# Gated cross-attention with routed experts: the bias folds and the x normalisation of the opening on VectorE, the first bias column on TensorE

## The chip, the cores and the metric

The program runs on one core of a Trainium2 chip. That core has a matrix engine (TensorE, PE in the profile, with its weight loads as PEld), VectorE (DVE), ScalarE (ACT), GpSimd (POOL) and SyncE (SP), which here only issues transfers. Each engine runs its own list of instructions in order and waits on semaphores for the others. The metric is the device time of one execution in microseconds, the median over runs.

## The reference

Two stages over x and ctx, each 8 x 512 x 512 in float32, with eight 512 x 512 weight matrices and eight experts of 512 x 512:

```python
xn = _layernorm(x)                                  # over the last axis, eps 1e-5
Q_char = xn @ Wq_c.T + bq_c;   K_sub = ctx @ Wk_s.T + bk_s;   V_sub = ctx @ Wv_s.T + bv_s
char2sub = softmax(Q_char @ K_sub.T / sqrt(512)) @ V_sub
Q_sub = ctx @ Wq_s.T + bq_s;   K_char = xn @ Wk_c.T + bk_c;   V_char = xn @ Wv_c.T + bv_c
sub2char = softmax(Q_sub @ K_char.T / sqrt(512)) @ V_char
gate = sigmoid([char2sub, sub2char] @ Wg.T + bg)
x1 = x + tanh(g_xattn) * (gate * char2sub + (1 - gate) * sub2char)
h = _layernorm(x1);  p = softmax(h @ router_w + router_b)     # 8 experts
out = x1 + tanh(g_ffn) * max(p) * (h @ expert_w[argmax(p)] + expert_b[argmax(p)])
```

## The kernel before

**Numbers.** Each float32 operand of a product is kept as two parts, HI (rounded) and LO (what is left), and a product is three passes, HI x HI, HI x LO, LO x HI. ScalarE writes HI as a copy into the `arena`, VectorE subtracts it from the source and writes LO. `product` (L154) is twelve matmuls of 128 x 128 on 128 x 512 for one tile of 128 rows, four blocks of the contraction by three passes.

**The fold of weights.** Queries and keys are never made apart. `weights_part` (L192) computes one matrix per direction (d = 0 char to sub, d = 1 sub to char), the product of the query and the key weights; scores are then the (normalised) rows times that matrix (q_pair, steps Q), times the other side's rows (steps S). The bias of the queries enters as a row and a constant, that of the keys as a column: `u_row`, `u_const` (added to the scores' maxima through a dot product of every row, steps XD and CD) and `c_col` (added when ScalarE reads the queries out of PSUM, L1178). Each comes from a sum over the four row blocks of a raw weight matrix, each block multiplied by a column of the bias vector (this is the fold proper), and a small product on TensorE that sums over the partitions (steps FOLD0 to FOLD2).

**Steps.** One list of step names sets the order on all engines; each engine walks it and runs its own part of each step. A name is a kind, a direction where there is one, and an index. The opening's list is `opening_steps` (L180), the first batch's is in `steps_of_a_batch` (L496, names at L521); batches 1 to 6 run in a loop and the last one apart, then the experts. The kinds that the text speaks of:

- W00 to W03 and W10 to W13: HI and LO of the first and second pair of raw query and key weights, block by block. AC, AD: the first direction's matrix on TensorE, by blocks. AE00 to AE03: its HI and LO out of PSUM. A10 to A13, AE10 to AE13: the same for the second matrix.
- XS, XN, XT of batch 0: statistics of a 128-row tile of x on VectorE (L1372, L1373), `deviation` on GpSimd (three operations on 128 x 1: L1490 to L1492), the normalised rows on ScalarE (L1241), transposes on TensorE (L1035) with HI and LO (L1304). B transposes the bias vectors into columns, BC makes their products.
- ACC00 to ACC03: the first direction's column fold on VectorE (L404 a product, L407 products with a sum). SC: the other folds; ScalarE multiplies a block by its bias column (L295) into one of three buffers, GpSimd adds it to the sum (L361).
- FOLD0: c_col of direction 0 (four one-column products of the summed block, L476). FOLD1: u_const and u_row of direction 0 (L479, L480). FOLD2: all three of direction 1. VectorE copies each out (L421 to L424) and counts `fold_read`.
- CT: HI and LO of the transposed context. WT: HI and LO of the late weights, the two value matrices (WV_S, WV_C) and the two halves of the gate's (WG_C, WG_S), four blocks each, in the order of `LATE`. V: the values. S: scores and exponentials. PT: transposes of the probabilities. U: the probabilities times the values.

**Places and transfers.** SyncE's list (L948 to L973) loads the first weights and x, the second pair, context rows, small vectors, then the late weights and the transposed context. Late weights go raw into the LO half of their own slot, except WV_S, whose slot holds the second pair's query weights until A13 is done: its four blocks land in rows borrowed from later steps (`late_rows`, L649: two of x_tile, normed and diff; 15.67 to 17.56 us), and the first residual loads wait for their splits. WG_C waits for `folded_col`, WG_S for the context's splits, WV_C for the second matrix. GpSimd fills a buffer with a constant once FOLD2's turn comes (L365), from which ScalarE issues five transfers that fill the token lists in DRAM.

## Time and profile before

| what | us |
|---|---|
| runs | 1146.42, 1145.25, 1148.66 (median 1146.42) |
| profiled execution | 1147.86 |
| its span (first to last instruction) | 1146.1 |
| TensorE busy | 1126.0 (98%) |
| VectorE busy | 708.2 (62%) |
| ScalarE busy | 460.8 (40%) |
| GpSimd busy | 209.8 (18%) |
| chain that ended last: TensorE | 88% |

Times in the rows are from the start of the span. A busy time is the sum of the intervals in which an engine works; matmuls overlap their neighbours, so a row of matmuls can end after the next one has started. The clock that the chip granted to TensorE over the run is 0.995 of the full one, 2.4 GHz; where it is 0.50, TensorE runs at 1.2 GHz.

### The profile page before, as it was taken

Reading aid. Unit: us, or ns where it says so; the run is one execution under the profiler, and the core shown is the slowest. Engines: PE = TensorE matmul, PEld = TensorE weight load, DVE = VectorE, ACT = ScalarE, POOL = GpSimd, SP = SyncE. Lnnn points to the kernel's source line nnn. Section 1 sums busy time; section 2 is a strip of 40 time slices with the busy share of each in tenths; the row PEclk is TensorE's granted clock in tenths of the full one; section 3 lists DMA queues with packets and bytes.
Section 4 is the critical chain, followed back from the end, with each engine's and each line's share of the span. In section 5 each row is a group of like instructions: output and inputs, shape, how many; then the busy total and the mean of one; then the engine's idle time right before and its main releaser. Section 6 shows DMA issues by size and latency. Waiting matters only on the chain.

```text
span 1146.1 us, 17654 instructions
## 1 busy us (share of the span) xinstructions
PE 1126.0 (98%) x5741; PEld 925.1 (81%) x5741; DVE 708.2 (62%) x1494; ACT 460.8 (40%) x815; POOL 209.8 (18%) x339
## 2 busy tenths in 40 slices
PE   8899999999999999999999999999999999999998
PEld 7678888888888888888888888888888888877776
DVE  6666646565656655764566456646565658689655
ACT  5544423342344324432444134423342345554332
POOL 2400101020102100110011011101020101257664
PEclk9999999999999999999999999999999999999999
DMA  8142102021202120212121211113020312677683
GB/s 282 58 168 74 38 28 102 19 68 28 101 22 73 27 101 9 78 35 64 46 58 37 64 64 33 61 27 101 18 67 0 138 47 78 204 250 216 201 263 106
DMA packets 63523, 99.01 MB, mean 86 GB/s; under 512 B 20506, under 2 KB 21046, under 8 KB 63480
## 3 DMA queue, kind: packets, MB, share of 16 engines
q1 hardware_dynamic: 53312, 72.64, 20.8%
q0 software_dynamic: 7264, 19.20, 5.0%
q10 hardware_dynamic: 2904, 6.63, 1.6%
q8 instruction: 23, 0.38, 0.1%
q14 instruction: 20, 0.16, 0.0%
HBM read 71.15 MB, written 29.12 MB: 87 GB/s over the span
## 4 chain that ended last, share of the span: by engine, by line
PE 88%; issue 3%; SPq 2%; POOL 2%; DVE 2%; DMA 2%; ACT 1%; POOLq 0%; ACTq 0%; DVEq 0%
PE mm L161 59%; PE u L1083 15%; PE tr L1035 6%; PE u L161 4%; PE tr L161 1%; SPq L1612 1%; PE tr L1130 1%; DMA in_tile<-x_rows,u_row 1%; SPq L1613 1%; POOL slot_as_f L361 1%; PE mm L1863 1%; POOL out L1692 1%; DMA pairs_as_f<-in_x 0%; DMA probs<-in_L_ffn_expert_b 0%; DVE slot_as_f L1839 0%
## 5 line engine op out<-in xcount | busy, mean ns | idle before, releaser
L161 PE MATMUL mm<-arena 128*128 128x512 f32 x1536 | 376.1, 397 | 3.4 <-DVE arena L1304 3.4
L161 PEld LDWEIGHTS mm<-arena 128*128 128x128 f32 x1536 | 285.4, 189 | 61.4 <-issue 2.3
L1083 PE MATMUL u<-arena 128*128 128x512 f32 x768 | 189.6, 397 | 0.0
L161 PE MATMUL mm<-arena,q_pair 128*128 128x512 f32 x768 | 179.7, 391 | 0.9 <-ACT probs L1187 0.9
L161 PEld LDWEIGHTS mm<-arena,q_pair 128*128 128x128 f32 x768 | 143.0, 188 | 30.4 <-ACT probs L1187 1.3
L1083 PEld LDWEIGHTS u<-arena 128*128 128x128 f32 x768 | 140.1, 188 | 28.0 <-DVE arena L429 0.4
L1304 DVE TENSOR_TENSOR arena<-mm,arena 128x512 fp32r<-128x512 f32 x65 | 44.9, 691 | 86.5 <-ACT arena L1182 85.1
L1178 ACT ACTIVATE q_pair<-mm,c_col 128x512 fp32r<-128x512 f32 x64 | 44.2, 690 | 125.2 <-PE mm L161 120.7
L1305 DVE SCALAR_TENSOR_TENSOR q_pair<-mm,c_col,q_pair 128x512 fp32r<-128x512 f32 x64 | 48.0, 750 | 68.9 <-ACT q_pair L1178 67.3
L1182 ACT ACTIVATE arena<-mm 128x512 fp32r<-128x512 f32 x64 | 38.4, 599 | 125.2 <-PE mm L161 125.2
L161 PE MATMUL mm<-c2s_pair,arena 128*128 128x512 f32 x360 | 87.1, 391 | 0.0
L1187 ACT ACTIVATE probs<-mm,neg_top 128x512 f32<-128x512 f32 x64 | 44.3, 692 | 105.3 <-DVE neg_top L1331 105.3
L161 PE MATMUL mm<-q_pair,arena 128*128 128x512 f32 x360 | 86.4, 389 | 0.0
L161 PE MATMUL u<-arena,q_pair 128*128 x312 | 77.9, 399 | 2.0 <-DVE q_pair L1824 2.0
L1490 POOL TENSOR_SCALAR mv_x<-mv_x 128x1 f32<-128x1 f32 x28 | 12.6, 450 | 363.6 <-DVE mv_x L1373 363.6
L161 PEld LDWEIGHTS mm<-q_pair,arena 128*128 128x128 f32 x360 | 67.6, 188 | 14.0
L161 PEld LDWEIGHTS mm<-c2s_pair,arena 128*128 128x128 f32 x360 | 67.1, 188 | 13.6
L1304 DVE TENSOR_TENSOR arena<-tr,arena 128x512 fp32r<-128x512 f32 x95 | 63.9, 685 | 20.2 <-ACT arena L1191 16.4
L1327 DVE TENSOR_REDUCE mx<-mm 128x1 f32<-128x512 f32 x64 | 44.2, 691 | 50.9 <-PE mm L161 50.8
L1490 POOL TENSOR_SCALAR stats<-stats 128x1 f32<-128x1 f32 x32 | 7.9, 247 | 351.8 <-DVE stats L1405 351.5
L161 PEld LDWEIGHTS u<-arena,q_pair 128*128 128x128 f32 x312 | 56.8, 188 | 13.5 <-issue 2.4
L1214 ACT ACTIVATE probs<-mm,bg_half 128x512 f32<-128x512 f32 x30 | 20.7, 691 | 115.7 <-PE mm L161 115.7
(227 smaller groups left out, 1517.8 us busy)
## 6 DMA issues: line engine op xcount, KB each, us to landing
slot_as_f<-in_ctx_by_columns SPq DMA_DIRECT2D x8, 1024.0 KB, 5.6
in_tile<-in_ctx SPq DMA_DIRECT2D x31, 256.0 KB, 2.6
x_tile<-in_x SPq DMA_DIRECT2D x29, 256.0 KB, 2.7
x_rows<-x_tile SPq DMA_DIRECT2D x29, 256.0 KB, 2.1
in_tile<-in_x SPq DMA_DIRECT2D x28, 256.0 KB, 2.7
x_rows_early<-x_tile SPq DMA_DIRECT2D x28, 256.0 KB, 2.3
probs<-in_L_ffn_expert_b SPq DMA_DIRECT2D x21, 256.0 KB, 5.0
slot_as_f<-in_L_ffn_expert_w SPq DMA_DIRECT2D x4, 1024.0 KB, 5.6
```

Of the source, the lines that this page charges most:

```text
L161: last = pe.matmul(bank, lhsT(a, c), rhs(b, c), start=start and n == 0, stop=stop and n == C * len(PASSES) - 1)
L361: pool.tensor_tensor(folded[d][i], folded[d][i], scaled[n % SCALED], ALU.add).then_inc(folded_up, 1)
L1035: last = pe.transpose(bank[:, tile(n)], block_of(n), ident[:])
L1083: last = pe.matmul(u_bank[m][:], v_pair[:, i % 2, a, tile(m)], pt_pair[:, i % 2, p], start=i == 0 and n == 0, stop=i == T - 1 and n == 2)
L1178: act.activation(q_pair[:, HI, i], bank[:], ACT.Identity, bias=c_col[:, d, i:i + 1]).then_inc(q_hi, 1)
L1182: act.activation(v_pair[:, i % 2, HI], bank[:], ACT.Copy).then_inc(v_hi, 1)
L1187: act.activation(probs[:, i], bank[:], ACT.Exp, bias=neg_top[:, d, i:i + 1], scale=SCALE, accum_out=p_sum[:, d, i:i + 1]).then_inc(exp_don ...
L1214: act.activation(probs[:, i], bank[:], ACT.Tanh, bias=bg_half[:, i:i + 1], scale=0.5).then_inc(tanh_done, 1)
L1304: return dve.tensor_tensor(to, bank, f32(hi), ALU.subtract)
L1305: return dve.scalar_tensor_tensor(to, bank, bias, f32(hi), ALU.add, ALU.subtract)
L1327: then(dve.reduce_max(mx[:, d, i:i + 1], bank[:], axis=AX))
L1490: then(pool.tensor_scalar(rstd, var, EPS, None, ALU.add))
```

## The change

The sums over row blocks leave ScalarE and GpSimd: VectorE does all of them, a product for the first block and products with a sum for the others, behind the splits of the second weights (SC). FOLD0 has no sum any more: TensorE multiplies each raw block by its bias column and accumulates over the four blocks, and the step moves from behind Q00 to ahead of it, into `mm_bank[0]`; Q00 waits until VectorE has copied the column out. FOLD1 moves behind A11, FOLD2 behind A13, both into transposes' banks.

The x tiles of batch 0 are normalised by VectorE (subtract the mean, multiply), which also adds epsilon; GpSimd keeps the power only. The second pair's query weights take the slot of the first pair's, so WV_S is free from the start: the value weights land there at once, LATE begins with them, and their eight splits stand before and within the scores, ScalarE's half (WH) and VectorE's half (WL) placed apart, as for the second matrix (AH, AL). The raw context columns of batch 0 go to the slot PAIRS, the fourth context tile to `normed`, the fill buffer to `x1_tile`, and it is filled behind the fourth power; the transfers of the lists are issued at WT4 to WT8, after V00. The first residual loads wait for those transfers.

```diff
-LATE = (WG_C, WV_S, WV_C, WG_S)
+LATE = (WV_S, WV_C, WG_C, WG_S)
...
-               XN3 XT2 XT3 AE02 AE03 ACC02 ACC03 W10 BC0"""
+               XT2 XT3 FOLD0 AE01 AE02 AE03 W10 BC0"""
...
-    bank, b_bank, row_bank = k.u_bank, k.mm_bank[0], k.mm_bank[0]
-    column_bank = (k.u_bank[3], k.mm_bank[1], k.mm_bank[1])
+    bank, b_bank, row_bank = k.u_bank, k.mm_bank[0], k.tr_bank[0]
+    column_bank = (k.mm_bank[0], k.tr_bank[1], k.tr_bank[1])
...
-    pair = [[arena[:, WG_S], arena[:, PAIRS]], [arena[:, WV_S], arena[:, WV_C]]]
+    pair = [[arena[:, WG_S], arena[:, PAIRS]], [arena[:, WG_S], arena[:, WV_C]]]
...
-            elif kind == "SC":
-                for n in range(d + 1):
-                    if i == 0 and n == 0 and d == 0:
-                        act.wait_ge(b_ready, 1)
-                    to = folded[d][n]
-                    if i > 0:
-                        to = scaled[added[0] % SCALED]
-                        if added[0] >= SCALED:
-                            act.wait_ge(folded_up, added[0] - SCALED + 1)
-                        added[0] += 1
-                    act.activation(to, raw[d][n][:, i], ACT.Copy, scale=column(d, n, i)).then_inc(scaled_up, 1)
...
-            if kind == "SC" and c > 0:
-                for i in range(d + 1):
-                    n = added[0]
-                    if d == 0:
-                        pool.wait_ge(scaled_up, c + 1)
-                    else:
-                        pool.wait_ge(scaled_up, C + 2 * c + i + 1)
-                    if c > 1:
-                        pool.wait_ge(folded_up, n - d)
-                    pool.tensor_tensor(folded[d][i], folded[d][i], scaled[n % SCALED], ALU.add).then_inc(folded_up, 1)
-                    added[0] += 1
-            elif kind == "FOLD" and c == 2:
-                pool.wait_ge(group_mm, C)
+            if kind == "FOLD" and c == 2:
                 pool.memset(fill_i, N).then_inc(filled, 1)
...
-            elif kind == "ACC":
-                dve.wait_ge(raw_loaded[i], 32)
-                if i == 0:
-                    dve.wait_ge(b_ready, 1)
-                    ins = dve.tensor_scalar(folded[0][1], raw[0][1][:, i], column(0, 1, i), None, ALU.mult)
-                else:
-                    dve.wait_ge(folded_col, i)
-                    ins = dve.scalar_tensor_tensor(folded[0][1], raw[0][1][:, i], column(0, 1, i), folded[0][1],
-                                                   ALU.mult, ALU.add)
-                ins.then_inc(folded_col, 1)
+            elif kind == "SC":
+                for n in range(d + 1):
+                    if i == 0:
+                        ins = dve.tensor_scalar(folded[d][n], raw[d][n][:, i], column(d, n, i), None, ALU.mult)
+                    else:
+                        dve.wait_ge(folded_up, folded_so_far(d, n, i - 1))
+                        ins = dve.scalar_tensor_tensor(folded[d][n], raw[d][n][:, i], column(d, n, i), folded[d][n],
+                                                       ALU.mult, ALU.add)
+                    ins.then_inc(folded_up, 1)
...
                 if i == 0:
-                    pe.wait_ge(folded_col, C)
-                    pe.wait_ge(group_lo, C)
+                    pe.wait_ge(b_ready, 1)
+                    for m in range(C):
+                        for c in range(C):
+                            last = pe.matmul(column_bank[0][:, m:m + 1], raw[0][1][:, c, m * P:(m + 1) * P],
+                                             column(0, 1, c), start=c == 0, stop=c == C - 1)
                 else:
-                    pe.wait_ge(folded_up, (C - 1, 3 * (C - 1))[i - 1])
+                    at = i - 1
+                    pe.wait_ge(folded_up, folded_so_far(at, at, C - 1))
                     pe.wait_ge(fold_read, i)
-                at = i // 2
-                if i != 1:
-                    for m in range(C):
-                        last = pe.matmul(column_bank[i][:, m:m + 1], folded[at][1][:, m * P:(m + 1) * P], ones[:, 0:1],
-                                         start=True, stop=True)
-                if i != 0:
+                    if at == 1:
+                        for m in range(C):
+                            pe.matmul(column_bank[i][:, m:m + 1], folded[1][1][:, m * P:(m + 1) * P], ones[:, 0:1],
+                                      start=True, stop=True)
                     pe.matmul(column_bank[i][:, C:C + 1], ones, b_const[:, at:at + 1], start=True, stop=True)
                     last = pe.matmul(row_bank[:], ones, folded[at][0], start=True, stop=True)
                 last.then_inc(fold_mm, 1)
...
-        names = """Q00 FOLD0 W11 SM0 Q01 W12 W13 Q02 SC00 SC01 SC02 Q03 SC03 WT0 A10 SC10 FOLD1 SC11 WT1 SC12 SC13 XD0
...
+        names = """Q00 W11 SM0 Q01 W12 Q02 W13 SC00 SC01 Q03 SC02 SC03 A10 SC10 WT0 A11 SC11 SC12 FOLD1 SC13 XD0 CT0 A12
...
-    late_rows = (x1_tile[:, 0], x1_tile[:, 1], normed[:], diff[:])
...
+                        if here == 0:
+                            pe.wait_ge(weights.fold_read, 1)
...
-                        pe.wait_ge(wt_lo, C * (d + 2))
+                        pe.wait_ge(wt_lo, C * (d + 1))
...
-                    dve.bn_aggr(x_stat_of(bb, i)[:, 0:2], bn_x[:]).then_inc(x_stats, 1)
+                    aggregated = dve.bn_aggr(x_stat_of(bb, i)[:, 0:2], bn_x[:])
+                    if here_first and rel == 0:
+                        then(aggregated)
+                        var, rstd = (x_stat_of(bb, i)[:, n:n + 1] for n in (1, 2))
+                        dve.tensor_scalar(rstd, var, EPS, None, ALU.add).then_inc(x_stats, 1)
+                    else:
+                        aggregated.then_inc(x_stats, 1)
                     dve.wait_ge(x_stats, per_batch(bb, i))
+                elif kind == "XN" and here_first and rel == 0:
+                    dve.wait_ge(x_scaled, per_batch(bb, i))
+                    rows, stat = x_of(bb, i), x_stat_of(bb, i)
+                    dve.tensor_scalar(rows, rows, stat[:, 0:1], stat[:, 2:3], ALU.subtract,
+                                      ALU.mult).then_inc(x_normed, 1)
...
-        sp.wait_ge(wt_lo, C * (LATE.index(WV_S) + 1))
+        sp.wait_ge(weights.drams_filled, 16 * FILLS)
...
-                    deviation(x_stat_of(bb, i)).then_inc(x_scaled, 1)
+                    stat = x_stat_of(bb, i)
+                    if isinstance(bb, int) and bb == 0:
+                        pool.tensor_tensor(stat[:, 2:3], stat[:, 2:3], minus_half[:], ALU.pow).then_inc(x_scaled, 1)
+                    else:
+                        deviation(stat).then_inc(x_scaled, 1)
```

The line numbers of the changed kernel are its own: `product` stands at L162 there, FOLD0 at L444, the transposes at L1000, FOLD2's column at L452, the bias rows at L454 and L455. TensorE's list from the last two transposes of x to the first scores, before:

```order
L1035 MATMUL tr<-ident,pairs_as_f 128x128 x4
L1035 MATMUL mm<-ident,pairs_as_f 128x128 x4
L161 MATMUL mm<-arena 128x512 x12
L476 MATMUL u<-slot_as_f 128x1 x4
L161 MATMUL mm<-arena 128x512 x36
L161 MATMUL u<-arena 128x512 x12
L479 MATMUL mm<-slot_as_f 128x1
L480 MATMUL mm<-slot_as_f 128x512
L161 MATMUL u<-arena 128x512 x24
L476 MATMUL mm<-slot_as_f 128x1 x4
L479 MATMUL mm<-slot_as_f 128x1
L480 MATMUL mm<-slot_as_f 128x512
```

The same place of the changed kernel, on TensorE:

```order
L1000 MATMUL tr<-ident,pairs_as_f 128x128 x4
L1000 MATMUL mm<-ident,pairs_as_f 128x128 x4
L444 MATMUL mm<-slot_as_f 128x1 x16
L162 MATMUL mm<-arena 128x512 x48
L162 MATMUL u<-arena 128x512 x24
L454 MATMUL tr<-slot_as_f 128x1
L455 MATMUL tr<-slot_as_f 128x512
L162 MATMUL u<-arena 128x512 x24
L452 MATMUL tr<-slot_as_f 128x1 x4
L454 MATMUL tr<-slot_as_f 128x1
L455 MATMUL tr<-slot_as_f 128x512
L162 MATMUL mm<-arena,q_pair 128x512 x48
```

FOLD0 has sixteen products instead of four and stands ahead of the 48 matmuls of Q00 to Q03; FOLD1 comes after two of the A products instead of one, FOLD2 after all four. VectorE's list behind the fourth statistics of x, before (L404 and L407 are the column fold, `tr` and `mm` the transposed x, L429 the first matrix):

```order
L1373 BN_AGGR slot_as_f<-bn_x 128x2
L404 TENSOR_SCALAR slot_as_f<-slot_as_f 128x512
L1304 TENSOR_TENSOR arena<-tr,arena 128x4x128
L407 SCALAR_TENSOR_TENSOR slot_as_f<-slot_as_f 128x512
L1304 TENSOR_TENSOR arena<-tr,arena 128x4x128
L429 TENSOR_TENSOR arena<-u,arena 128x512 x2
L1304 TENSOR_TENSOR arena<-tr,arena 128x4x128
L1304 TENSOR_TENSOR arena<-mm,arena 128x4x128
L429 TENSOR_TENSOR arena<-u,arena 128x512 x2
L407 SCALAR_TENSOR_TENSOR slot_as_f<-slot_as_f 128x512 x2
```

And in the changed kernel, where L1336 adds epsilon, L1343 normalises, L1265 is the half of the transposed x, L404 that of the first matrix and L396 copies FOLD0's column:

```order
L1332 BN_AGGR slot_as_f<-bn_x 128x2
L1336 TENSOR_SCALAR slot_as_f<-slot_as_f 128x1
L1265 TENSOR_TENSOR arena<-tr,arena 128x4x128
L1343 TENSOR_SCALAR pairs_as_f<-pairs_as_f,slot_as_f 128x512
L1265 TENSOR_TENSOR arena<-tr,arena 128x4x128
L1343 TENSOR_SCALAR pairs_as_f<-pairs_as_f,slot_as_f 128x512
L404 TENSOR_TENSOR arena<-u,arena 128x512
L1265 TENSOR_TENSOR arena<-tr,arena 128x4x128
L1265 TENSOR_TENSOR arena<-mm,arena 128x4x128
L396 COPY c_col<-mm 128x4
L404 TENSOR_TENSOR arena<-u,arena 128x512 x3
```

The column fold is gone, two normalisations stand between the halves, and the copy of the column stands ahead of three of the first matrix's halves. Further on, VectorE's list of the changed kernel around the queries' LO (L1266) holds the folds (L379, L382), with the last split of the second weights (L388) ahead and FOLD1's copies (L398, L399) among them:

```order
L388 TENSOR_TENSOR arena<-slot_as_f,arena 128x512 x2
L379 TENSOR_SCALAR slot_as_f<-slot_as_f 128x512
L382 SCALAR_TENSOR_TENSOR slot_as_f<-slot_as_f 128x512
L1266 SCALAR_TENSOR_TENSOR q_pair<-mm,c_col,q_pair 128x512
L382 SCALAR_TENSOR_TENSOR slot_as_f<-slot_as_f 128x512 x2
L379 TENSOR_SCALAR slot_as_f<-slot_as_f 128x512 x2
L1265 TENSOR_TENSOR arena<-slot_as_f,arena 128x512
L382 SCALAR_TENSOR_TENSOR slot_as_f<-slot_as_f 128x512 x4
L398 TENSOR_SCALAR u_const<-tr 128x1
L399 COPY u_row<-tr 128x512
L382 SCALAR_TENSOR_TENSOR slot_as_f<-slot_as_f 128x512 x2
```

Before, this stretch of VectorE held the splits and the queries' halves alone; the twelve fold instructions are new to it.

## Rows read from the trace of the kernel before

**Rows 1.** Windows by stretch: busy us (instructions) per engine, granted clock, DMA.

```profile
core 0: us, PE busy (x) PEld busy (x) DVE busy (x) ACT busy (x) POOL busy (x), PEclk, DMA share, GB/s
0.00:68.63 68.63, 58.51 (x254) 46.07 (x254) 45.99 (x91) 37.49 (x69) 22.06 (x42) 0.95 0.57 198
...
160.00:1000.00 840.00, 839.92 (x4337) 693.28 (x4336) 501.28 (x1103) 325.95 (x586) 97.61 (x196) 1.00 0.20 61
```

**Rows 2.** TensorE's timeline: start, length, instruction, count, idle time before and its releaser.

```profile
21.44 4.62 PE L161 MATMUL mm<-arena 128*128 128x512 f32 x12 [1.41 <-DVE arena L1304]
25.89 0.95 PE L476 MATMUL u<-slot_as_f 128*128 128x1 f32 x8
26.70 8.45 PE L161 MATMUL mm<-arena 128*128 128x512 f32 x36
34.99 2.88 PE L161 MATMUL u<-arena 128*128 128x512 f32 x12
39.11 0.35 PE L479 MATMUL mm<-slot_as_f 128*128 128x1 f32 x2 [1.24 <-issue]
...
39.87 6.05 PE L161 MATMUL u<-arena 128*128 128x512 f32 x24
47.99 1.05 PE L476 MATMUL mm<-slot_as_f 128*128 128x1 f32 x8 [2.07 <-POOL slot_as_f L361]
...
50.30 4.32 PE L161 MATMUL u<-arena 128*128 128x512 f32 x12
...
63.64 3.03 PE L161 MATMUL mm<-arena,q_pair 128*128 128x512 f32 x12 [0.86 <-ACT probs L1187]
68.63 4.57 PE L161 MATMUL mm<-arena 128*128 128x512 f32 x12 [1.95 <-DVE arena L1304]
73.04 0.60 PE L1035 MATMUL tr<-ident,probs 128*128 128x128 f32 x4
...
94.32 11.04 PE L161 MATMUL mm<-arena 128*128 128x512 f32 x48
```

**Rows 3.** Windows of one microsecond with their granted clock (PEclk), columns as in Rows 1.

```profile
22.00:23.00 1.00, 1.00 (x4) 0.80 (x3) 1.00 (x2) 0.67 (x2) 0.00 (x0) 0.50 0.41 156
...
70.00:71.00 1.00, 1.00 (x3) 0.72 (x3) 0.71 (x3) 0.28 (x2) 0.00 (x0) 0.50 0.00 0
```

**Rows 4.** VectorE's timeline, opening and middle of the first batch.

```profile
9.33 0.70 DVE L1372 BATCH_NORM_STATS2 bn_x<-pairs_as_f 128x6 f32<-128x512 f32 x1 [0.99 <-DMA pairs_as_f<-in_x]
10.17 0.18 DVE L1373 BATCH_NORM_AGGREGATE slot_as_f<-bn_x 128x2 f32<-128x6 f32 x1
10.38 1.29 DVE L413 TENSOR_TENSOR arena<-slot_as_f,arena 128x512 fp32r<-128x512 f32 x2
...
16.38 0.49 DVE L404 TENSOR_SCALAR slot_as_f<-slot_as_f 128x512 f32<-128x512 f32 x1
16.78 0.68 DVE L1304 TENSOR_TENSOR arena<-tr,arena 128x512 fp32r<-128x512 f32 x1
17.38 0.74 DVE L407 SCALAR_TENSOR_TENSOR slot_as_f<-slot_as_f 128x512 f32<-128x512 f32 x1
...
45.24 3.25 DVE L1304 TENSOR_TENSOR arena<-slot_as_f,arena 128x512 fp32r<-128x512 f32 x2 [1.38 <-ACT arena L1225]
48.41 0.74 DVE L1377 CUSTOM_DVE_ANT_0 junk<-pairs_as_f,u_row,u_const 128x512 bf16<-128x512 f32 x1
```

**Rows 5.** Durations of L479's instructions: ns min/median/max, first and last start.

```profile
L479 PEld LDWEIGHTS mm<-slot_as_f x4: 186/190/294, 39.1 to 49.0; 128*128 128x128 f32 x4
L479 PE MATMUL mm<-slot_as_f x4: 242/250/353, 39.1 to 49.0; 128*128 128x1 f32 x4
```

**Rows 6.** ScalarE's timeline: the first use of FOLD0's column.

```profile
27.21 0.69 ACT L1178 ACTIVATE q_pair<-mm,c_col 128x512 fp32r<-128x512 f32 x1 [4.54 <-DVE c_col L421]
```

**Rows 7.** GpSimd's timeline: the folds' additions and the list fill.

```profile
34.47 13.47 POOL L361 TENSOR_TENSOR slot_as_f<-slot_as_f 128x512 f32<-128x512 f32 x9 [16.22 <-ACT slot_as_f L295]
47.88 0.88 POOL L365 MEMSET slot_as_f<- 128x944 int32 x1
```

114 lines of the change are left out of this document (46 added, 68 removed).

## The prediction

> **What bounds the kernel now.** I read the stretches first: in the table of windows TensorE is busy for 839.92 of the 840.00 us from 160 to 1000, and for 58.51 of the first 68.63 [rows 1]. The change touches the opening and the splits of four weight matrices, and what follows is TensorE at its peak, so anything won is won in the opening, where TensorE's line has gaps. TensorE's timeline says where they lie, each with its releaser [rows 2]: 1.41 us on VectorE's split halves before the first queries Q00 at 21.44, 1.24 before the first bias row at 39.11, 2.07 on GpSimd's additions before the second folds at 47.99, 0.86 on the probabilities at 63.64, and 1.95 on VectorE again before the first values V00 at 68.63. The other loss is not a wait. Twelve matmuls take 4.62 us at 21.44, 4.32 at 50.30 and 4.57 at 68.63, while thirty-six take 8.45 at 26.70, about 2.8 for twelve [rows 2]. The granted clock is 0.50 in the first and the last of these, the lower of its two levels, 1.2 GHz [rows 3]; each of the three follows a stretch in which TensorE had little to do. So the question is when VectorE lets Q00 start, and whether TensorE then runs without a gap to the first transposes of probabilities (PT00, now at 73.04). After PT00 I cost the change at nothing: the splits moved there stand between products of which none waits [rows 1].
>
> **1. The opening up to FOLD0.** VectorE becomes the engine that sets it. It starts the first x statistics at 9.33, their aggregation 0.84 later and the next instruction 0.21 after that [rows 4]. One statistics step with its new 1x1 addition, priced as the aggregation, is 0.84 + 0.21 + 0.21 = 1.26. A product by a column starts at 16.38 and the next instruction at 16.78 (0.40); the split half there is followed after 0.60 [rows 4]. The normalisation (one operand, two columns) is priced as the first, a weight split as two of the second. To the end of the fourth normalisation: 4 x 1.26 + two weight splits 2 x 1.20 + 4 x 0.40 + two transposed halves 2 x 0.60 = 10.24, at 19.6. The last four transposes come 0.1 later and are 0.60 long, of which whatever follows overlaps some 0.16 (rows of 36 end 0.16 after the next one starts) [rows 2]: FOLD0 starts at 20.1. ScalarE loses four normalisations and GpSimd eight of twelve small operations; VectorE's steps here find their inputs ready, so that buys no time.
>
> **2. FOLD0 itself.** Sixteen one-column products against raw weights replace four. The trace has a product as two instructions: four were 8, from 25.89 to 26.70, so 0.10 each [rows 2]. Sixteen are 32. At 0.10 each FOLD0 takes 3.2, the lower bound; if each stands alone with the longest of its kind, 0.353 [rows 5], 11.3, the upper one. I take a value near the lower end, since that row is this very operation: half of them at 0.10 and half at 0.148, which is 0.10 x 353/242, the longest over the shortest at L479, because I expect the clock to fall here as it had by 22 [rows 3]. That is 4.0, to 24.1. From the first instruction after the old FOLD0 (26.70) to ScalarE's first use of the column (27.21) it took 0.51 [rows 2, 6], and Q00 now waits for the same copy: 24.6. Three halves of the first matrix stand behind that copy on VectorE and are done at 24.5 + 3 x 0.60 = 26.3; the last quarter of Q00 needs the last of them and comes no sooner. Q00 at the low level takes 4.45 (21.44 to 25.89), so Q01 starts at 29.05; call it E. Before, TensorE turned from Q00 to other work at 25.89: the opening gets 3.2 us longer, with the new FOLD0 in it, and FOLD0's old 0.81 goes from what follows.
>
> On TensorE's weight loads, the longest at L479 is 294 ns and the shortest 186 [rows 5]; that group has one of its two places in the low stretch. The Trainium skill, "TensorE: Matmul & The Clock Gate", section "LDWEIGHTS (loading the stationary operand)", gives a load as its columns divided by 1.2, with no term for the clock: an estimate of 107 ns for 128 columns and 3.4 us for FOLD0 at either level, E 0.6 earlier and the time 0.6 lower. The two durations disagree with it, so the sum stays.
>
> **3. From E to PT00.** TensorE's work there: Q01 to Q03, A10 to A13, S00 to S03 and V00 are twelve products of 12 matmuls. Forty-eight take 11.04 at 94.32 [rows 2], 10.88 without the overlap, so 2.72 for one and 32.64 for twelve. The first bias row is 1.37: A11 and A12 end at 45.92, and 5.44 back from there is 40.48, 1.37 after 39.11. The second, with its column, is 2.31 (47.99 to 50.30). The sum is 36.35. Before, 25.89 to 73.04 was 47.15. The difference of 10.8 is made of four waits (1.24 + 2.07 + 0.86 + 1.95 = 6.1), the low clock at 50.30 and 68.63 (1.6 + 1.85), FOLD0's 0.8 and about 0.4 of hand-overs. It is won only if VectorE keeps up with its new load: one product (0.49) and three product-sums (0.74) for the first fold, twice that for the second, 8.1 us in all [rows 4]. I walked its list with these durations from E:
> - A10 is due at E + 8.2; the last split of the second weights, behind Q02's low half, ends at 8.2 to 8.3.
> - FOLD1 is due at 13.7; the first fold ends at 11.2.
> - FOLD2 is due at 20.5; the second fold ends at 17.4, the reading of the first bias row included.
> - S00 is due at 22.8; the four context splits end at 21.2.
> - V00 is due at 33.7; the last value-weight half ends at 33.3.
> What goes with the old way is GpSimd's row of nine additions, 13.47 us [rows 7], ten ScalarE products, and their drag on VectorE: a pair of halves took 3.25 at 45.24, beside them, against 1.29 at 10.38 [rows 4]. The value weights land early in their own slot, so that their splits no longer wait for borrowed rows, whose last one V00 waited for. The list fill, 0.88 of GpSimd [rows 7], moves to about 18.5, and what it fills for is asked for after V00.
>
> On that fill: at 48.41 a VectorE instruction with two SBUF inputs ran in 0.74, its usual length, while the fill ran [rows 4, 7]. The Trainium skill, "SBUF — State Buffer", section "Who interferes with whom", says that VectorE's two-port modes, which a product by a column can enter, and a GpSimd instruction lock each other out for a whole instruction. The fill now comes behind the fourth power, next to the last two normalisations; by the rule the last could start up to 0.88 late, E with it, and 6.8 would be won instead of 7.6. No row has such a pair side by side, so I leave it at nothing.
>
> **The sum.** PT00 starts at 29.05 + 36.35 = 65.4 instead of 73.04: 7.6 us saved. The profiled execution took 1147.86 us, 1146.1 of span and 1.76 around it; the saving gives 1140.2 for that run. The median of the runs is 1146.42, 1.4 lower, so the prediction is 1138.8 us.
>
> **Rivals.**
> - *The clock stays full through FOLD0 and Q00.* FOLD0 ends at 23.4, Q00 is held by the last halves at about 25.7 and ends at 26.45; E + 36.35 = 62.8, saved 10.2, 1136.2 us. For it: FOLD0 fills what used to be a gap. Against it: the long matmuls came in all three places that followed a thin stretch [rows 2], and this stretch is no shorter.
> - *VectorE falls behind in the middle.* Two of the five due times have 0.4 or less of slack. If its list runs 10% longer (21 us up to the context splits), TensorE waits about 2.1 us before the scores or the values, and the clock drops once (1.85): saved 3.6, 1142.8 us.
> - *No gain to speak of.* FOLD0 at its upper bound of 11.3 ends at 31.4, E is 31.4 + 0.5 + 4.45 = 36.4 and PT00 72.7: 1146.1 us. Other waits in the place of the old ones would end between that and the case above.
> - *Slower.* FOLD0's loads and products do not overlap at all and the clock is low: 0.294 + 0.353 = 0.647 each [rows 5], 20.7 for 32. Then E = 45.8, PT00 is at 82.1, 9.1 us lost, 1155.5 us. It decides from 0.36 us each, where FOLD0 takes 11.6. For it: each product accumulates on the one before, which the old four didn't. Against it: the accumulating matmuls at 94.32 follow each other at 0.23 [rows 2], and the old four at 0.10.
> - *Not what it says.* If a normalisation on VectorE costs a full pass of 0.74 instead of 0.40, step 1 ends 1.4 later and 6.2 is saved; this stays in the forecast's own range.
>
> **How the numbers follow.** Forecast 0.62 (its own range 1136 to 1141.5), full clock 0.12, VectorE behind 0.14, no gain 0.06, slower 0.06. Within 0.3% (3.4 us, about what a measurement of this kernel can tell from no change) are "no gain" and half of "VectorE behind", 0.13; slower is 0.06; faster the rest, 0.81. The range 1135.5 to 1143.2 takes in the forecast, full clock and most of "VectorE behind".
>
> **What would show it.** In the profile after: 32 instructions of the new FOLD0 from about 20 for about 4 us; Q00 with long matmuls behind them and Q01 near 29; no TensorE wait on GpSimd; no gap over 0.5 us between Q01 and PT00, and PT00 near 65.4; no granted clock of 0.50 after 30 us. The prediction is wrong if FOLD0 takes over 6 us, if the first fold ends after A11 does, or if V00 waits again for its weights' halves, each readable as a wait in TensorE's list.

## The result

The changed kernel takes 1142.58 us in the median of 15 runs (1139.69 to 1145.01); the kernel before took 1146.34 in 15 (1143.96 to 1148.74). The ratio is 0.9967, with a 95% interval of 0.9956 to 0.9977: faster by 3.8 us, half of the 7.6 that were forecast. The time lies in the range that was given and outside the forecast's own range of 1136 to 1141.5. The profiled execution took 1143.94 us, 1142.2 of span, 3.9 less than the span before.

TensorE's timeline after, from the third transposes of x to the first transposes of probabilities, with the columns of [rows 2], answers to it row by row:

```profile
19.89 0.63 PE L1000 MATMUL tr<-ident,pairs_as_f 128*128 128x128 f32 x4 [0.94 <-DVE pairs_as_f L1343]
20.85 0.66 PE L1000 MATMUL mm<-ident,pairs_as_f 128*128 128x128 f32 x4 [0.33 <-DVE pairs_as_f L1343]
21.34 5.78 PE L444 MATMUL mm<-slot_as_f 128*128 128x1 f32 x32
27.42 13.63 PE L162 MATMUL mm<-arena 128*128 128x512 f32 x48 [0.30 <-issue]
41.10 5.73 PE L162 MATMUL u<-arena 128*128 128x512 f32 x24
46.67 0.28 PE L454 MATMUL tr<-slot_as_f 128*128 128x1 f32 x2
...
47.35 6.03 PE L162 MATMUL u<-arena 128*128 128x512 f32 x24
53.22 0.95 PE L452 MATMUL tr<-slot_as_f 128*128 128x1 f32 x8
...
54.79 11.61 PE L162 MATMUL mm<-arena,q_pair 128*128 128x512 f32 x48
66.24 2.90 PE L162 MATMUL mm<-arena 128*128 128x512 f32 x12
69.20 0.63 PE L1000 MATMUL tr<-ident,probs 128*128 128x128 f32 x4
```

Behind the start of Q00 at 27.42 no row has a wait in brackets: the waits of 1.24, 2.07, 0.86 and 1.95 us of [rows 2] are gone, and so is the slow clock at the second matrix and at V00 (2.90 for twelve matmuls instead of 4.57). PT00 starts at 69.20 instead of 73.04. But FOLD0 takes 5.78 us, and Q00, which begins at 27.42, lasts until Q01 starts at 32.94. The 48 matmuls of Q00 to Q03 are one row, so Q01's start is worked out: the 24 matmuls at 41.10 begin three products behind it, and 3 x 2.72 back is 32.94.

Windows of one microsecond, columns as in [rows 1], show the clock (PEclk) ahead of, in and behind FOLD0:

```profile
19.00:20.00 1.00, 0.11 (x1) 0.14 (x2) 1.00 (x2) 0.00 (x0) 0.46 (x1) 1.00 0.06 8
...
21.00:22.00 1.00, 1.00 (x11) 1.00 (x10) 0.99 (x2) 0.61 (x2) 0.00 (x0) 1.00 1.04 406
22.00:23.00 1.00, 1.00 (x9) 1.00 (x8) 0.69 (x1) 1.00 (x4) 0.00 (x0) 0.74 0.98 375
...
26.00:27.00 1.00, 1.00 (x6) 1.00 (x5) 0.00 (x0) 0.00 (x0) 0.00 (x0) 0.50 0.64 232
...
31.00:32.00 1.00, 1.00 (x4) 0.81 (x3) 0.00 (x0) 0.00 (x0) 0.00 (x0) 0.50 0.72 277
32.00:33.00 1.00, 1.00 (x5) 0.77 (x4) 0.00 (x0) 0.10 (x1) 0.00 (x0) 0.64 0.00 0
```

The clock falls to 1.2 GHz within the window from 22 to 23, at about 22.5, and is back only late in the window from 32 to 33, at about 32.7, when FOLD0 and nearly all of Q00 are over. In the trace FOLD0's instructions start 0.11 us apart up to the fall and 0.21 us apart behind it: 11 of the 32 ran at the full clock and 21 at the low one. (A count in a window takes in instructions that only reach into it.) Before the change the low stretch there was about 21.7 to 25.1 (0.86 in the window from 21 to 22, 0.94 in the one from 25 to 26) and held no FOLD0 [rows 2, 3].

VectorE's timeline after, in the opening, and GpSimd's fill beside it:

```profile
16.24 0.54 DVE L1343 TENSOR_SCALAR pairs_as_f<-pairs_as_f,slot_as_f 128x512 f32<-128x512 f32 x1
...
18.55 1.20 DVE L1343 TENSOR_SCALAR pairs_as_f<-pairs_as_f,slot_as_f 128x512 f32<-128x512 f32 x1
19.66 0.67 DVE L1265 TENSOR_TENSOR arena<-tr,arena 128x512 fp32r<-128x512 f32 x1
20.26 0.53 DVE L1343 TENSOR_SCALAR pairs_as_f<-pairs_as_f,slot_as_f 128x512 f32<-128x512 f32 x1
```

```profile
18.58 0.89 POOL L341 MEMSET x_tile<- 128x944 int32 x1
```

Three of the four normalisations take 0.53 to 0.55 (the first, at 13.32, is not shown), the one that starts 0.03 us ahead of the list fill 1.20, and the last one and TensorE's last transposes come that much later.

### The profile page after: what moved, and what is told of

Its sections match the earlier page's. It is cut to its first block, busy times and chain, and to the rows that moved or that the text cites. A ratio compares the mean times of both kernels' runs of the same rounds, so it can differ in the third digit from the quotient of the medians.

```text
span 1142.2 us, 17661 instructions
## 1 busy us (share of the span) xinstructions
PE 1128.9 (99%) x5765; PEld 929.3 (81%) x5765; DVE 713.4 (62%) x1510; ACT 449.5 (39%) x799; POOL 196.0 (17%) x322
## 4 chain that ended last, share of the span: by engine, by line
PE 90%; DMA 2%; DVE 2%; issue 2%; POOL 1%; SPq 1%; ACT 0%; POOLq 0%; DVEq 0%; ACTq 0%
PE mm L162 60%; PE u L1050 15%; PE tr L1000 6%; PE u L162 5%; DMA in_tile<-x_rows,u_row 1%; PE tr L162 1%; PE mm L1835 1%; PE tr L1097 1%; POOL out L1664 1%; PE mm L444 0%; DMA pairs_as_f<-in_x 0%; DVE slot_as_f L1811 0%; DVE arena L1265 0%; DMA probs<-in_L_ffn_expert_b 0%; DVE arena L388 0%
## 5 line engine op out<-in xcount | busy, mean ns | idle before, releaser
L162 PE MATMUL mm<-arena 128*128 128x512 f32 x1536 | 375.2, 397 | 0.3 <-issue 0.3
L162 PEld LDWEIGHTS mm<-arena 128*128 128x128 f32 x1536 | 285.3, 189 | 57.7 <-issue 0.4
L162 PE MATMUL mm<-arena,q_pair 128*128 128x512 f32 x768 | 179.9, 392 | 0.0
L162 PEld LDWEIGHTS mm<-arena,q_pair 128*128 128x128 f32 x768 | 143.1, 188 | 29.8 <-issue 0.5
L1265 DVE TENSOR_TENSOR arena<-mm,arena 128x512 fp32r<-128x512 f32 x65 | 45.0, 692 | 83.4 <-ACT arena L1147 81.9
L1266 DVE SCALAR_TENSOR_TENSOR q_pair<-mm,c_col,q_pair 128x512 fp32r<-128x512 f32 x64 | 48.0, 751 | 69.8 <-ACT q_pair L1143 68.2
L162 PE MATMUL mm<-c2s_pair,arena 128*128 128x512 f32 x360 | 87.2, 392 | 0.0
L162 PE MATMUL mm<-q_pair,arena 128*128 128x512 f32 x360 | 86.4, 390 | 0.0
L162 PE MATMUL u<-arena,q_pair 128*128 x312 | 78.0, 399 | 1.2 <-DVE q_pair L1796 1.2
L162 PEld LDWEIGHTS mm<-q_pair,arena 128*128 128x128 f32 x360 | 67.6, 188 | 14.0
L162 PEld LDWEIGHTS mm<-c2s_pair,arena 128*128 128x128 f32 x360 | 67.1, 188 | 13.7
L1265 DVE TENSOR_TENSOR arena<-tr,arena 128x512 fp32r<-128x512 f32 x95 | 64.0, 686 | 19.9 <-ACT arena L1156 16.1
L1309 DVE SCALAR_TENSOR_TENSOR probs<-probs,u 128x512 f32<-128x512 f32 x32 | 22.0, 687 | 72.7 <-ACT probs L1180 72.6
L162 PEld LDWEIGHTS u<-arena,q_pair 128*128 128x128 f32 x312 | 56.8, 188 | 12.5 <-issue 1.4
```

Source lines behind the costliest of these rows:

```text
L162: last = pe.matmul(bank, lhsT(a, c), rhs(b, c), start=start and n == 0, stop=stop and n == C * len(PASSES) - 1)
L1265: return dve.tensor_tensor(to, bank, f32(hi), ALU.subtract)
L1266: return dve.scalar_tensor_tensor(to, bank, bias, f32(hi), ALU.add, ALU.subtract)
L1309: dve.scalar_tensor_tensor(mix, mix, 1.0, u_bank[i][:], ALU.subtract, ALU.mult).then_inc(nd_used, 1)
```

## The experiments

TensorE's line in each kernel, from its own timeline; Q01's start is worked out as above where it has no row of its own. Sixteen products of FOLD0 are given with the length of their row, four with the time until Q01 starts. The median is of the timed runs; the two kernels profiled twice have both executions. A ratio in the text is to the kernel before, timed again beside each kernel: its median was 1146.34 us beside the changed one, 1146.76 beside xn_on_scalar, kept_busy, fold0_in_gap and fold0_behind_q00, 1146.38 beside fill_later, wide_between, old_fold0 and old_opening, and 1145.74 beside the last two. So a difference of a microsecond between two medians of this table is not safe.

| kernel | last transposes of x | FOLD0: start, length | Q01 | PT00 | median us |
|---|---|---|---|---|---|
| before | 19.37 | 25.89, 0.8 | 26.7 | 73.04 | 1146.34 |
| changed | 20.85 / 20.79 | 21.34, 5.8 / 21.28, 4.9 | 32.9 / 31.2 | 69.20 / 67.51 | 1142.58 |
| fill_later | 20.07 | 20.56, 3.6 | 29.2 | 65.43 | 1141.24 |
| xn_on_scalar | 19.14 | 19.64, 5.1 | 29.6 | 65.90 | 1140.36 |
| kept_busy | 20.87 | 21.37, 3.9 | 31.3 | 67.61 | 1140.49 |
| wide_between | 21.31 | 21.72, 6.8 | 33.6 | 69.92 | 1143.65 |
| fold0_in_gap | 24.30 | 18.93, 4.6 | 32.1 | 68.33 | 1142.81 |
| fold0_behind_q00 | 20.89 / 20.01 | 25.83, 3.6 / 24.93, 4.2 | 29.3 / 29.0 | 65.96 / 68.19 | 1145.45 |
| old_fold0 | 21.28 | 28.10, 0.9 | 29.0 | 65.61 | 1139.92 |
| old_opening | 19.64 | 24.57, 0.8 | 25.4 | 61.98 | 1136.63 |
| old_opening_busy | 19.61 | 24.54, 0.8 | 25.3 | 61.95 | 1138.00 |
| old_opening_folds_back | 19.53 | 25.95, 0.8 | 26.8 | 65.24 | 1139.14 |

**The list fill.** GpSimd's fill waits until FOLD2 has been read:

```diff
             if kind == "FOLD" and c == 2:
+                pool.wait_ge(fold_read, 3)
                 pool.memset(fill_i, N).then_inc(filled, 1)
```

> The changed kernel with the list fill on GpSimd held back until FOLD2's copies, near 56, instead of running from 18.6 to 19.5 beside the third normalisation, which took 1.20 us instead of 0.54. Theory (the two lock each other out): the third normalisation takes 0.55, the last starts near 19.6 instead of 20.26, FOLD0 near 20.7 instead of 21.3, and Q01 0.6 us earlier, if the clock falls and comes back at the same distance from the work: about 1142.0 us. Rival (the third normalisation is long for another reason): it takes 1.2 us again and nothing moves.

Measured 1141.24 us (1139.59 to 1142.12), ratio to before 0.9961 (0.9947 to 0.9975). VectorE's timeline of this kernel:

```profile
18.42 0.53 DVE L1344 TENSOR_SCALAR pairs_as_f<-pairs_as_f,slot_as_f 128x512 f32<-128x512 f32 x1
18.88 0.68 DVE L1266 TENSOR_TENSOR arena<-tr,arena 128x512 fp32r<-128x512 f32 x1
19.48 0.53 DVE L1344 TENSOR_SCALAR pairs_as_f<-pairs_as_f,slot_as_f 128x512 f32<-128x512 f32 x1
```

The normalisation at 18.42 takes 0.53, and FOLD0 starts 0.78 earlier, 0.13 of it because the first tile of x came at 9.49 instead of 9.62. Beside the first profile of the changed kernel seven more have x normalised on VectorE and the fill in its place: in each the third normalisation took 1.20. In this execution FOLD0 also ran at the full clock, 3.6 us, which the theory didn't promise; the medians differ by 1.3 us and the intervals of the two ratios overlap, so the 0.65 is shown by the rows and not by the times.

**The x normalisation.** This part alone goes back to ScalarE and GpSimd:

```diff
-                elif kind == "XN" and not (first and rel == 0):
+                elif kind == "XN":
...
-                    aggregated = dve.bn_aggr(x_stat_of(bb, i)[:, 0:2], bn_x[:])
...
+                    dve.bn_aggr(x_stat_of(bb, i)[:, 0:2], bn_x[:]).then_inc(x_stats, 1)
...
+                    deviation(x_stat_of(bb, i)).then_inc(x_scaled, 1)
```

> The changed kernel with one part undone: x of the first batch is normalised by ScalarE again, with GpSimd's three small operations a tile. By the prediction's step 1 VectorE sets the opening and loses 4 x 0.40 and four small additions of 0.2: the last transposes of x start near 19 instead of 20.85. Theory (the clock): TensorE then has no thin stretch of that size, FOLD0 begins near 19.5 and most of it runs at the full clock; Q01 starts between 28 and 31 instead of 32.9, the time is 1138.5 to 1141 us. Rival (the normalisation on VectorE is worth its place, or the wait moves to GpSimd's three operations): the transposes start no earlier than 20.5 and the time is 1142 us or more.

Measured 1140.36 us (1138.45 to 1142.31), ratio 0.9945 (0.9928 to 0.9961). The last transposes start at 19.14 instead of 20.85. So the normalisation on VectorE delays the opening by 1.7 us, of which 0.65 is the one beside the fill; ScalarE had the time for it. FOLD0, from 19.64, still took 5.1 us: the clock fell in it, at about 21.5, though TensorE had stood still for only 0.42 us before. Q01 and the time lie in the theory's ranges, but only 17 of the 32 instructions ran at the full clock.

**FOLD0's sixteen products.** First with FOLD0 as four products of a column that VectorE sums, behind Q00 (old_fold0, its core):

```diff
-                    for m in range(C):
-                        for c in range(C):
-                            last = pe.matmul(column_bank[0][:, m:m + 1], raw[0][1][:, c, m * P:(m + 1) * P],
-                                             column(0, 1, c), start=c == 0, stop=c == C - 1)
+                    for m in range(C):
+                        last = pe.matmul(column_bank[0][:, m:m + 1], folded[0][1][:, m * P:(m + 1) * P], ones[:, 0:1],
+                                         start=True, stop=True)
```

> The changed kernel with FOLD0 alone undone: four products of a column that VectorE sums, behind Q00; the sum's four instructions stand behind the first matrix's halves. x stays normalised by VectorE. Theory (sixteen narrow products and their clock cost 4 to 5 us): Q00 starts near 23.0, Q01 near 28, the transposes of probabilities near 64.5: about 1138 us. Rival (the change's loss is the later normalisation, not FOLD0): Q01 starts no earlier than 31 and the time is 1141 us or more.

Measured 1139.92 us (1137.96 to 1142.41), ratio 0.9947 (0.9931 to 0.9962): 2.7 us under the changed kernel by the medians, 2.3 by the ratios, whose intervals just overlap. TensorE's timeline at Q00:

```profile
23.34 4.61 PE L162 MATMUL mm<-arena 128*128 128x512 f32 x12 [1.41 <-DVE arena L1277]
28.10 1.05 PE L454 MATMUL u<-slot_as_f 128*128 128x1 f32 x8
29.02 8.45 PE L162 MATMUL mm<-arena 128*128 128x512 f32 x36
```

Q01 starts 3.9 us earlier than in the first profile of the changed kernel and 2.2 earlier than in the second, so the rival fell. It is later than the expected 28, since the clock fell at Q00 here (4.61 us for its twelve matmuls) as it does before the change.

Then with the sixteen products moved. In fold0_in_gap they stand ahead of the last two transposes of x:

```diff
-               XT2 XT3 FOLD0 AE01 AE02 AE03 W10 BC0"""
+               AE01 AE02 AE03 FOLD0 XT2 XT3 W10 BC0"""
```

> The changed kernel with FOLD0 moved ahead of the third and fourth transposes of x, behind the end of the first matrix, and the first matrix's halves and the column's copy moved with it on VectorE and ScalarE. Theory (the clock): FOLD0 starts near 18.8 with the clock full and takes 3.2 to 3.5 us; it fills the wait for the normalised rows; the last transposes end near 22.6, Q00 starts near 24.6 instead of 27.4 and runs at the low level for all or most of its length, Q01 starts near 29.7 instead of 32.9, and the time is about 1139.5 us. Rival (FOLD0 slow by itself): FOLD0 takes 5.8 us at the full clock too, Q00 starts near 27, and the time stays at 1142 to 1143 us.

Measured 1142.81 us (1141.05 to 1144.58), ratio 0.9967 (0.9953 to 0.9982): nothing won. Windows of this kernel, columns as before:

```profile
20.00:21.00 1.00, 1.00 (x11) 1.00 (x11) 1.00 (x3) 0.29 (x1) 0.00 (x0) 1.00 0.27 55
21.00:22.00 1.00, 1.00 (x8) 1.00 (x8) 1.00 (x2) 0.00 (x0) 0.00 (x0) 0.67 0.84 299
```

Here no gap lies ahead of FOLD0: TensorE goes from the first matrix into it at 18.93, and the clock falls in the window from 21 to 22 all the same. Nor is FOLD0 slow by itself: until then its instructions started 0.11 us apart. The time is the rival's, but not for its reason, and the theory missed too: the clock fell in the one-column products although TensorE is marked busy in them. In fold0_behind_q00 they stand behind Q00, in a bank of the transposes, and Q00's wait for the column's copy goes:

```diff
-    column_bank = (k.mm_bank[0], k.tr_bank[1], k.tr_bank[1])
+    column_bank = (k.tr_bank[1], k.tr_bank[1], k.tr_bank[1])
...
-               XT2 XT3 FOLD0 AE01 AE02 AE03 W10 BC0"""
+               XT2 XT3 AE01 AE02 AE03 W10 BC0 FOLD0"""
...
-                        if here == 0:
-                            pe.wait_ge(weights.fold_read, 1)
...
+                    if here == 0 and d == 0 and i == 0:
+                        weights_run(("FOLD", 0, 0, 0))
```

> The changed kernel with FOLD0, still sixteen products, put behind Q00 as before the change, in a bank of the transposes, so that Q00 does not wait for it. Theory (the clock): Q00 starts near 23.0 as soon as the last halves of x are there, runs at the low level until about 26.5 and ends near 27.7; FOLD0 behind it finds the full clock and takes 3.2 to 3.5 us; Q01 starts near 31.2 instead of 32.9, 1.7 us less than the changed kernel: about 1140.8 us. Rival (FOLD0 slow by itself): it takes 5.8 us there too, Q01 starts near 33.5, and the time is 1143 us or more.

Measured 1145.45 us (1140.55 to 1146.77), ratio 0.9994 (0.9984 to 1.0003). Its profile is of the fastest execution, in which the clock did not fall in the opening: Q00 took 2.9 us, FOLD0 3.6. The median is on the side of the rival, but this FOLD0 is not slow. So the kernel was run once more:

> The kernel of fold0_behind_q00 once more, for a second look: the profile taken of it was its fastest execution (1140.55 us, no fall of the clock), the other ten took 1143.5 to 1146.8. Theory (the sixteen narrow products let the clock fall and run slowly behind Q00 as they did ahead of it): an execution of 1144 us or more shows FOLD0 at 5 to 6 us or the clock at 0.50 in Q01 to Q03, with Q01 starting 3 to 5 us later than 29.3. Rival (the loss lies elsewhere): FOLD0 takes 3.6 us again and Q01 starts within 1 us of 29.3, with the loss at another place.

It took 1143.14 us. TensorE's timeline, and two windows of it:

```profile
24.93 4.24 PE L444 MATMUL tr<-slot_as_f 128*128 128x1 f32 x32
29.02 11.03 PE L162 MATMUL mm<-arena 128*128 128x512 f32 x36
```

```profile
27.00:28.00 1.00, 1.00 (x10) 1.00 (x10) 0.00 (x0) 0.00 (x0) 0.00 (x0) 0.88 0.06 16
28.00:29.00 1.00, 1.00 (x6) 1.00 (x7) 0.00 (x0) 0.00 (x0) 0.00 (x0) 0.50 0.01 2
```

The clock fell inside FOLD0 again, with full-width products ahead of it, and Q01 to Q03 paid: 11.03 us for 36 matmuls instead of 8.45. What the executions of 1145 to 1147 us lose beyond that, no profile shows.

**Extra work for the clock.** In kept_busy five wide matmuls fill the gap ahead of the third transposes; in wide_between eight more stand among the sixteen products, in a bank of the transposes, so that FOLD0 also waits until half of the transposed x has been read:

```diff
                 first_matrix(i, range(C // 2, C))
+                pe.wait_ge(b_ready, 1)
+                for n in range(5):
+                    pe.matmul(b_bank[:], pair[0][0][:, HI, i, 0:P], pair[0][1][:, HI, i], start=True, stop=True)
...
+                            if c % 2 == 0:
+                                pe.matmul(k.tr_bank[1][:], pair[0][0][:, HI, 3, 0:P], pair[0][1][:, HI, 3], start=True, stop=True)
```

> The changed kernel with five extra matmuls of 128x512 (1.13 us) on TensorE between the end of the first matrix and the third transposes of x, where it idled from 18.8 to 19.9; their result is thrown away. Theory (the clock): the granted clock fell at 22.5 because TensorE had little to do from 18.7 to 20.9, and the one-column products of FOLD0 then ran at the low level and didn't bring it back. With the gap filled FOLD0 takes 3.2 to 3.5 us instead of 5.8, Q00 about 3 instead of 5.5, Q01 starts near 28.5 instead of 32.9, and the time is about 1138 us against 1142.6. Rival (FOLD0 slow by itself, or bringing the clock down by itself): FOLD0 still takes over 5 us, or the clock falls during it or in Q00; the gain is under 1 us.

> The run kept_busy (five extra wide matmuls ahead of the third transposes) with eight more matmuls of 128x512, one ahead of every two of FOLD0's sixteen products; their results are thrown away. Theory (one-column products count for the clock like idleness, whatever stands ahead of them): with wide ones between them the granted clock stays 1.00 through FOLD0 and Q00; FOLD0 with the extra work takes 5.0 to 5.7 us, Q00 about 2.9 instead of 5.7, Q01 starts near 30 instead of 31.2: about 1139.3 us though 1.8 us of work were added. Rival (the clock falls here for another reason, such as the transposes ahead): it falls near 25 again, Q01 starts at 33 or later, and the time is 1142 us or more.

Kept_busy took 1140.49 us (1140.45 to 1140.69), ratio 0.9952 (0.9935 to 0.9968), wide_between 1143.65 (1141.21 to 1145.39), ratio 0.9974 (0.9961 to 0.9986). The granted clock in both, the first window of kept_busy and the second of wide_between:

```profile
24.00:25.00 1.00, 1.00 (x9) 1.00 (x9) 0.00 (x0) 0.66 (x2) 0.00 (x0) 0.81 1.06 406
```

```profile
25.00:26.00 1.00, 1.00 (x9) 0.96 (x9) 0.00 (x0) 0.10 (x1) 0.00 (x0) 0.91 1.05 401
```

With the gap filled the fall came at about 24.6, so that FOLD0 ran at the full clock for most of its length (3.9 us), but Q00 then took 5.8 at the low level, where 3 was expected. That the filling moved it is not shown: with no filling the fall lay at 22.5 and 23.4 in the two profiles of the changed kernel and at 25.0 in that of fill_later. With wide products between, the clock fell near 25.8, as the rival had it, and Q01 and the time were the rival's too. The theory that the gap alone lets the clock fall is gone; that narrow products count like idleness is not proved either, because eight wide ones among them did not hold the clock.

**Both parts undone.** Old_opening keeps of the change what stands behind Q01 only: the other folds on VectorE, the value weights in their own slot, the new order of steps. It joins the edits of old_fold0 and xn_on_scalar, with the first list of steps as it was before.

> The changed kernel with two parts undone: up to Q00 the opening is the old one (x normalised by ScalarE, the column fold on VectorE between the halves, FOLD0 as four products behind Q00); the folds behind it on VectorE alone and the value weights in their own slot stay. Theory (the parts ahead of Q01 cost, the part behind it gains): Q00 starts near 21.4 and Q01 near 26.7 as before the change, and from there 36.3 us pass to the first transposes of probabilities: near 63.0 instead of 69.2, about 1136.4 us, better than both kernels. Rival (the later opening is what lets VectorE keep up with the folds): waits come back before the bias rows or the values, and the time is 1139 us or more.

Measured 1136.63 us (1135.33 to 1137.98), ratio to before 0.9918 (0.9895 to 0.9942): 9.7 us under the kernel before, 5.9 under the changed one (5.6 by the ratios, whose intervals lie apart), and 0.2 from the expected time. TensorE's timeline:

```profile
21.71 3.02 PE L162 MATMUL mm<-arena 128*128 128x512 f32 x12 [1.41 <-DVE arena L1277]
24.57 0.95 PE L454 MATMUL u<-slot_as_f 128*128 128x1 f32 x8
25.37 8.45 PE L162 MATMUL mm<-arena 128*128 128x512 f32 x36
...
61.98 0.63 PE L1010 MATMUL tr<-ident,probs 128*128 128x128 f32 x4
```

From Q01 to PT00 pass 36.6 us, with no wait in brackets: VectorE keeps up without the later start, and the rival fell. In this execution the clock did not fall at Q00, so that Q01 came 1.3 us and PT00 1.0 ahead of what was expected; that the median agrees to 0.2 is in part luck. Old_opening_busy adds eight wide matmuls in the waits ahead of Q00:

```diff
+                    if here == 0 and rel == 0 and i > 1:
+                        for _ in range((2, 6)[i - 2]):
+                            pe.matmul(mm_bank[0][:], arena[:, PAIRS, HI, 0, 0:P], arena[:, PAIRS, HI, 0], start=True, stop=True)
```

> The run old_opening with eight extra matmuls of 128x512 on TensorE, two in the wait before the last transposes of x and six in the wait before Q00 (1.8 us in all); their result is thrown away. Theory (a thin stretch lets the clock fall in some executions and not in others): with the stretch filled the clock stays full through Q00 in every execution, no run is above 1136.5 us and the median is 1135 to 1136 us against 1136.6. Rival (the clock's fall there has nothing to do with how busy TensorE is): the same median and the same spread of 2.6 us as old_opening.

Measured 1138.00 us (1137.14 to 1138.32), ratio 0.9937 (0.9921 to 0.9954). The clock was full through Q00 in its profile, as in that of old_opening, and the four runs lie within 1.2 us instead of 2.6. But the expected 1135 to 1136 did not come: PT00 is at 61.95, as in old_opening, and its span is 1.8 longer. That difference lies behind PT00, and the list of TensorE's waits from 1000 us on, among the experts, tells it (us in total, times, longest):

```profile
PE mm L1835 <- ACT pairs_as_f L1695: 2.5, 4, 1.3
PE u L162 <- DVE q_pair L1796: 2.1, 2, 1.1
```

against 1.6 and 1.4 us in old_opening. The end of the kernel has a spread of its own: from PT00 to the end of the span it is 1070.8 us in one profile (old_opening_folds_back, where TensorE waits 2.3 us there in all) and 1074.7 in another (xn_on_scalar, 5.8 us).

**The folds alone.** Old_opening_folds_back is old_opening with the remaining folds on ScalarE and GpSimd again, in the new order:

```diff
+                    act.activation(to, raw[d][n][:, i], ACT.Copy, scale=column(d, n, i)).then_inc(scaled_up, 1)
...
+                    pool.tensor_tensor(folded[d][i], folded[d][i], scaled[n % SCALED], ALU.add).then_inc(folded_up, 1)
```

> The run old_opening with the remaining folds given back to ScalarE (products) and GpSimd (additions), in the new order of steps; only the value weights' new place and that order are left of the change. Theory (VectorE's folds are what removed the wait on GpSimd): GpSimd's nine additions last about 13.5 us again and start near 33, so that FOLD2 waits 2 us or more for them, the clock falls once behind it, and the time is 1139.5 to 1141.5 us. Rival (the new order of steps alone removed that wait, FOLD2 being later): no wait before FOLD2 and 1136 to 1137.5 us.

Measured 1139.14 us (1137.69 to 1140.21), ratio 0.9953 (0.9936 to 0.9969). TensorE's timeline at FOLD2:

```profile
49.11 1.05 PE L480 MATMUL tr<-slot_as_f 128*128 128x1 f32 x8 [1.56 <-POOL slot_as_f L363]
```

The wait on GpSimd is back with 1.56 us, less than the 2 expected, and without a fall of the clock behind it; the time lies between those of theory and rival. From Q01 (26.75) to PT00 (65.24) pass 38.5 us, 1.9 more than in old_opening and 7.8 less than before the change (26.70 to 73.04, 46.3). So of the 9.7 us that were won behind Q01, the folds on VectorE are about 1.9 by the rows, and the value weights' own slot and the new order together are the rest; these two were not parted by a run. The medians put the folds at 2.5 us and the ratios at 4.0, but the clock also fell at Q00 in this profile (4.50 us for its twelve matmuls instead of 3.02), ahead of any fold that was moved.

**The changed kernel again.**

> The changed kernel once more, for a second look at where its clock falls. Theory: the clock falls again between 20 and 26 and stays low until TensorE has run wide matmuls for some us; FOLD0 takes between 3.3 us (full clock) and 6 us (low), Q00 5 to 5.8 us, and the part from Q01 to the first transposes of probabilities 36.3 us. Rival: that last part changes from execution to execution too, by over 0.5 us.

It took 1143.51 us. Durations of FOLD0's matmuls in the first and the second profile, one row of each (ns min/median/max):

```profile
L444 PE MATMUL mm<-slot_as_f x32: 169/352/354, 21.3 to 26.8; 128*128 128x1 f32 x32
```

```profile
L444 PE MATMUL mm<-slot_as_f x32: 169/250/353, 21.3 to 25.8; 128*128 128x1 f32 x32
```

The clock fell about 1 us later in the second, FOLD0 took 4.9 us, Q00 4.8, and Q01 started at 31.2. From Q01 to PT00 it was 36.3 us both times. PT00 came 1.7 us earlier than in the first profile (67.51), yet the span is only 0.4 shorter, since the part behind PT00 took 1.3 us longer (1074.3 instead of 1073.0).

## Why the prediction was half right

- **From E to PT00**: forecast 36.35, measured 36.26 (32.94 to 69.20) and 36.3 in the second execution. (The terms of the forecast add up to 36.32; and ScalarE's products were twelve, not ten, which no term uses.) None of the four waits came back, and the clock did not fall behind 33. VectorE's list, walked, held to 0.3 us: the last split of the second weights ended at E + 8.0 for 8.2 to 8.3, the second fold at 17.5 for 17.4, the last value-weight half at 33.1 for 33.3. How the gain divides the prediction did not say; by the run of the folds alone the smaller part of it is the folds'.
- **Step 1, the opening up to FOLD0**: forecast 20.1, measured 21.34. Of the 1.2 us, 0.3 is a later first tile of x (9.62 against 9.33), 0.65 the third normalisation beside the list fill, and some 0.2 that an undisturbed normalisation takes 0.46 to the next instruction instead of 0.40. The prediction named the collision with the fill and put it at nothing because no row had such a pair: that was the wrong choice, since the row at 48.41 [rows 4] was of another kind of instruction. The Trainium skill, "SBUF — State Buffer", section "Who interferes with whom", says that an instruction in a two-port mode and one of GpSimd lock each other out for a whole instruction, while one with two SBUF inputs collides only with a GpSimd instruction that reads SBUF. Both halves agree with the rows: 1.20 against 0.53 at 18.55, and 0.74 undisturbed at 48.41; that the normalisation ran in a two-port mode no row shows. The step had the four normalisations on VectorE in its sum, and rightly said that ScalarE's relief buys no time. What they cost against leaving them on ScalarE is 1.7 us, the collision included, by xn_on_scalar.
- **Step 2, FOLD0 and Q00**: forecast 4.0 and 4.45, with Q01 at 29.05; measured 5.8 (4.9 in the second execution) and 5.5 (4.8), with Q01 at 32.9 (31.2). The lower bound of 0.10 each is nearly right at the full clock: 0.11, or 3.6 us for 32 in fill_later. The first term that failed is the price at the low level: the prediction took 0.148, by the durations 353 and 242 of [rows 5], and the instructions start 0.21 apart there. With half of them at either level that alone makes about 5.2 us; the share at the low level, 21 of 32 instead of 16, adds 0.5. In the second execution only 12 were at the low level, and FOLD0 still took 4.9. The second term is Q00's length, taken from before the change, where the clock came back about 25; here it was away from 22.5 to 32.7, where the prediction's own signs wanted no 0.50 after 30 us, and Q00 ran at the low level nearly to its end. Why it stayed away so long stays open.
- **The rivals**: full clock through FOLD0 and Q00 came in neither profile of the changed kernel, and in one execution of fold0_behind_q00, where the two stand in the other order. VectorE falling behind, the two longer prices of FOLD0 (0.353 and 0.647 each) and a normalisation of 0.74 did not happen; FOLD0's longest average was 0.18. The page on weight loads, "TensorE: Matmul & The Clock Gate" in the Trainium skill, section "LDWEIGHTS (loading the stationary operand)", has by the estimate of the prediction FOLD0 at 3.4 us at either level; it took 3.6 at the full one (fill_later) and 5.8 with 21 of its 32 instructions at the low one, and its weight loads took some 192 ns at the one level and 333 to 337 at the other. The measurement decides against one price for both levels.

The sum of the misses, 1.2 + 1.6 (FOLD0 to Q00, 6.1 for 4.5) + 1.1 (Q00) = 3.9 us, is what Q01 came later than forecast in the first profile; PT00 was 3.8 later, and so is the median. That the two agree so well is in part luck: in the second execution PT00 was 2.1 later, and the time 1143.51 us all the same.

## What to carry to other kernels

A step that is moved onto the critical engine has to be priced there, even where it is short: two of this change's parts put work ahead of the first products, where VectorE and TensorE set the time, and took back 5.9 of 9.7 us. Moving many narrow products to TensorE costs more than their length at the full clock if the granted clock is low there or falls in them (0.21 us each here instead of 0.11); look at the windows' clock ahead of and behind such a step, and take the price from rows at either level. And before a fast VectorE instruction of one input is set beside one of GpSimd, look for the pair in a trace, and price it as locked where none shows it.
